# Two attentions and a mixture of experts in one kernel: small operations spread over the slots, and two expert tiles per slot at the end

**Profiler page.** The page is one execution under the profiler, slowest core; times in us unless marked ns, Lnnn a source line. Parts: engine busy times, 40 slices in busy tenths (PEclk is TensorE's granted clock), DMA queues, the critical chain, the costliest instruction groups (busy, mean ns, idle before and its releaser), DMA issues.

```text
span 1128.8 us, 23068 instructions
## 1 busy us (share of the span) xinstructions
PE 896.6 (79%) x6688; PEld 711.4 (63%) x6688; DVE 765.3 (68%) x2197; ACT 607.8 (54%) x2662; POOL 544.6 (48%) x594
## 2 busy tenths in 40 slices
PE   4998988889798888888988898879987655767552
PEld 3676766666576666677877687667766433556441
DVE  4566677777777777677777777787877664553442
ACT  3676775767576677566755676556654431310100
POOL 2236345645664664456434652477654565220232
PEclk8899999989899999799999999999999955885976
DMA  9971200310120021033423342134532313344552
GB/s 288 290 203 38 73 20 2 96 36 18 38 81 19 13 67 59 8 107 115 150 74 92 107 140 82 53 99 150 153 112 81 118 51 101 92 133 141 163 158 72
DMA packets 129580, 109.93 MB, mean 97 GB/s; under 512 B 15088, under 2 KB 115312, under 8 KB 129456
## 3 DMA queue, kind: packets, MB, share of 16 engines
q1 hardware_dynamic: 125360, 100.05, 30.3%
q0 software_dynamic: 4096, 8.40, 2.6%
HBM read 64.89 MB, written 43.52 MB: 96 GB/s over the span
## 4 chain that ended last, share of the span: by engine, by line
PE 40%; DVE 24%; issue 13%; ACT 10%; POOL 7%; DMA 4%; SPq 2%; DVEq 0%; POOLq 0%
ACT p_b L819 4%; PE ps_tt L524 4%; PE ps_px L690 4%; ACT p_a L808 3%; DVE nmax_a L908 3%; PE ps_wo L562 3%; PE ps_sa L450 3%; DVE pt_b L932 3%; DVE nmax_b L915 3%; PE ps_ob L588 3%; PE ps_tt L549 2%; PE ps_oa L575 2%; PE ps_sa L452 2%; PE ps_sa L451 2%; PE ps_ga L450 2%
## 5 line engine op out<-in xcount | busy, mean ns | idle before, releaser
L1239 POOL TENSOR_TENSOR p_a<-p_a,rden_a 128x512 f32<-128x512 f32 x128 | 133.1, 1040 | 332.7 <-DVE rden_a L938 332.5
L819 ACT ACTIVATE p_b<-ps_sb,nmax_b 128x128 f32<-128x128 f32 x512 | 182.4, 387 | 57.5 <-DVE nmax_b L915 49.4
L808 ACT ACTIVATE p_a<-ps_sa,nmax_a 128x128 f32<-128x128 f32 x512 | 180.6, 367 | 40.5 <-DVE nmax_a L908 39.4
L1246 POOL TENSOR_TENSOR p_b<-p_b,rden_b 128x512 f32<-128x512 f32 x128 | 133.1, 1040 | 71.8 <-DVE rden_b L944 71.2
L798 ACT ACTIVATE v_a<-ps_oa 128x256 f32<-128x256 f32 x128 | 49.0, 383 | 135.5 <-PE ps_oa L452 135.2
L819 ACT ACTIVATION_READ_ACCUMULATOR p_b<-ps_sb,nmax_b 128x1 f32 x512 | 116.8, 228 | 0.0
L950 DVE TENSOR_TENSOR g_lo<-ps_ga,g_hi 128x512 fp32r<-128x512 f32 x128 | 87.6, 684 | 39.5 <-ACT g_hi L827 38.7
L524 PE MATMUL ps_tt<-ident,p_a 128*128 128x128 f32 x512 | 80.4, 280 | 40.3 <-DVE ctx_lo L956 17.2
L549 PE MATMUL ps_tt<-ident,p_b 128*128 128x128 f32 x512 | 86.1, 295 | 32.1 <-DVE pt_a L924 27.7
L1331 POOL DMA_INDIRECT eg<-srt,idx x64 | 62.0, 968 | 93.7 <-DMA srt<-eo 68.3
L808 ACT ACTIVATION_READ_ACCUMULATOR p_a<-ps_sa,nmax_a 128x1 f32 x512 | 105.6, 206 | 0.0
(11 more groups left out here) (200 smaller groups left out, 2324.8 us busy)
## 6 DMA issues: line engine op xcount, KB each, us to landing
wst<-in_w_moe SPq DMA_DIRECT2D x92, 384.0 KB, 3.2
srt<-zeros SPq DMA_DIRECT2D x16, 1024.0 KB, 9.3
kqs<-kq_hi SPq DMA_DIRECT2D x32, 256.0 KB, 2.4
q_stk<-kqs SPq DMA_DIRECT2D x64, 96.0 KB
k_diag<-kqs SPq DMA_DIRECT2D x128, 48.0 KB
rows<-srt SPq DMA_DIRECT2D x92, 64.0 KB, 1.9
srt<-eo SPq DMA_DIRECT2D x92, 64.0 KB, 2.3
kqs<-kq_lo SPq DMA_DIRECT2D x32, 128.0 KB, 2.3
```

The lines of the kernel that those rows point to most:

```text
L808: a = act.activation(p_a[:, u % 2, h, :], sa[:, tok(h)], ACT.Exp, bias=nmax_a[:, u % 2, h:h + 1], accum_out=den_a[:, u % 2, h:h + 1])
L819: a = act.activation(p_b[:, w % 2, h, :], psb[:, tok(h)], ACT.Exp, bias=nmax_b[:, w % 2, h:h + 1], accum_out=den_b[:, w % 2, h:h + 1])
L1239: pool.tensor_tensor(p_a[:, u % 2], p_a[:, u % 2], rden_a[:, u % 2, :].unsqueeze(2).to_broadcast([P, Q4, P]), ALU.mult).then_inc(pna_done, 1)
L1246: pool.tensor_tensor(p_b[:, w % 2], p_b[:, w % 2], rden_b[:, w % 2, :].unsqueeze(2).to_broadcast([P, Q4, P]), ALU.mult).then_inc(pnb_done, 1)
```

**Timings so far.**

- time, median of 3 runs: 1128.02 us (1125.57 to 1128.68)
- profiled execution, its own time: 1130.55 us
- its span: 1128.8 us
- TensorE matmul, weight load: 896.6 us (79%), 711.4 us (63%)
- VectorE: 765.3 us (68%)
- ScalarE: 607.8 us (54%)
- GpSimd: 544.6 us (48%)
- mean granted TensorE clock: 0.903
- matmul busy, 200 to 600 us: 350.16 of 400 us
- matmul busy, 1020 to 1060 us: 25.24 of 40 us

**Computes.**

```python
x = x + cross_attention(layernorm(x), ctx)      # 16 heads of 64, ctx is 128 x 96 per sequence
h = layernorm(x, ln1)
x = x + causal_attention(h, wq, wk, wv, wo, bo) # 16 heads of 8
h = layernorm(x, ln2)
scores = h @ gate_w                             # 8 experts, top 2, softmax over the two
out_e = (silu(h @ w1[e]) * (h @ w2[e])) @ w3[e] # hidden width 256
x = x + sum over the two chosen e of weight_e * out_e
```

**Change tried.**

- The phases become (0, 1, 2, 3), (4, 5, 6) and (7): 39 + 31 + 15 = 85 tiles. The first tile comes at slot 97. In slots up to 131 every second slot has a tile, 18 in all; from slot 132 on each slot has two (67 tiles, the last in slot 166).
- The last stage's tiles use eight buffers for rows and weights, and four for results, which lie where `g_hi`, `g_lo` and `hat_hi` were; the program waits once for the first attention to end. Three buffers served all tiles before.
- SyncE reads the expert and the block number of a tile once each, and the store uses the register again. Before, the store read the block number anew.
- In the last stage ScalarE, not VectorE, copies the down-projection's result out of PSUM.
- VectorE's chains of dependent small operations (statistics, top two, ranks, the tile list) are cut into steps that stand in different places of a slot, or in the slots behind it.
- For groups 1 to 7, ScalarE copies the transposed context and the normalised input to `wide_f`, and GpSimd splits them into high and low parts; GpSimd also makes `hb_lo` and applies the first normalisation.

```diff
             def load_tile(i):
...
-                if i >= BUFS:
-                    sp.wait_ge(hmt_done, i - BUFS + 1)
-                sp.dma_start(rows[:, i % BUFS, :], srt[p][bass.ds(n, 1)].rearrange("n p d -> p (n d)")).then_inc(rows_in[i % BUFS], 16)
+                block_no[i] = n
+                prior = i - BUFS if not in_tail[i] else i - RING if i - RING >= T0 else -1
+                if i == T0:
+                    sp.wait_ge(sa_done, NU)
+                if prior >= 0:
+                    sp.wait_ge(hmt_done, prior + 1)
+                sp.dma_start(rows_of(i), srt[p][bass.ds(n, 1)].rearrange("n p d -> p (n d)")).then_inc(landed(i, "rows")[0], 16)
...
             def store_tile(i):
-                n = sp.value_load(tl[0:1, 1, i:i + 1], min_val=0, max_val=blocks_of[tile_phase[i]] - 1)
                 sp.wait_ge(eo_done, i + 1)
-                sp.dma_start(srt[tile_phase[i]][bass.ds(n, 1)].rearrange("n p d -> p (n d)"), eo[:, i % 2, :]).then_inc(
+                sp.dma_start(srt[tile_phase[i]][bass.ds(block_no[i], 1)].rearrange("n p d -> p (n d)"), eo_of(i)).then_inc(
...
 (TensorE's slot)
                 values(s)
+                for i in early_in(up_slot, s - 1):
+                    down(i)
+                for i in early_in(turn_slot, s):
+                    turn(i)
+                for i in late_in(up_slot, s, 0):
+                    up(i)
+                for i in late_in(turn_slot, s, 0):
+                    turn(i)
                 transposes_a(s - 1, s)
                 keys(s + KEYS_AHEAD)
                 output_a(s - 2)
...
+                transposes_b(s - 1 - OFF_B, s)
+                for i in downs_in(s, 0):
+                    down(i)
+                misc(s)
+                for i in early_in(up_slot, s):
+                    up(i)
+                for i in late_in(up_slot, s, 1):
+                    up(i)
+                for i in late_in(turn_slot, s, 1):
                     turn(i)
                 context_a(s - 1)
                 context_b(s - 1 - OFF_B)
                 extra(s)
+                for i in downs_in(s, 1):
+                    down(i)
...
 (ScalarE)
+            def late_copy(i):
+                act.wait_ge(dn_done, i + 1)
+                if i - EO_RING >= T0:
+                    act.wait_ge(*stored(i - EO_RING))
+                act.activation(eo_of(i), down_bank(i), ACT.Copy).then_inc(eo_done, 1)
...
                 for g, n in extra_in(s, "hat"):
...
+                        act.wait_ge(wide_lo, 2 * g - 1)
+                        act.activation(wide_f[:], tt[:], ACT.Copy).then_inc(ex_free, 1)
...
 (VectorE's slot, its first third)
-                for i in tiles_in(up_slot, s - 1):
+                max_a(s)
+                top_index(s, False)
+                weight_sum(s)
+                list_counts(s - 2, False)
+                list_expert(s - 3, False)
+                max_b(s - OFF_B)
+                for i in late_in(up_slot, s - 1, 1):
                     gated(i)
-                max_a(s)
-                max_b(s - OFF_B)
                 extra(s - 1)
+                place_base(s)
+                index_f32(s, False)
+                weight_recip(s)
+                list_sums(s - 2, False, (0,))
+                list_skipped(s - 3, False)
                 pt_copy_a(s - 1)
-                if s > X_STATS:
-                    norm_next(s)
+                apply_first(s)
+                next_stats(s)
...
 (GpSimd)
+            def split_wide(s):
+                for kind, hi, lo, m, rows in (("ctx", ctx_hi, ctx_lo, 1, DE), ("hat", hat_hi, hat_lo, 0, P)):
+                    for g, n in extra_in(s, kind):
+                        if g == 0:
+                            continue
+                        wide = wide_f[0:rows, :] if kind == "ctx" else wide_f[:].rearrange("p (b q) -> p b q", b=NB)
+                        pool.wait_ge(ex_free, extra_no(kind, g, 0))
+                        pool.tensor_copy(hi[:, g % 2], wide).then_inc(wide_hi, 1)
+                        pool.wait_ge(wide_hi, 2 * g - m)
+                        pool.tensor_tensor(lo[:, g % 2], wide, f32(hi[:, g % 2]), ALU.subtract).then_inc(wide_lo, 1)
+                for g, n in extra_in(s, "hb"):
+                    cols = slice(2 * P * n, 2 * P * n + 2 * P)
+                    pool.wait_ge(hbh_done, HALVES * g + n + 1)
+                    pool.tensor_tensor(hb_lo[:, cols], hb_f[:, cols], f32(hb_hi[:, cols]), ALU.subtract).then_inc(hbl_done, 1)
...
                 root_2(s)
+                apply_a(s)
+                split_wide(s - 1)
                 normalise_a(s)
...
-PHASES = ((0, 1, 2), (3, 4), (5, 6), (7,))
+PHASES = ((0, 1, 2, 3), (4, 5, 6), (7,))
```

More of the change, by code:

```diff
@@ L81, in build @@
     in_tail = [up_slot[i] > A_END for i in range(NT)]
+    T0 = in_tail.index(True)
     turn_slot = [up_slot[i] - in_tail[i] for i in range(NT)]
+    down_at = [(up_slot[i], 1) if up_half[i] == 0 and up_slot[i] <= B_END else
+               (up_slot[i] + 1, up_half[i] if up_slot[i] > B_END else 0) for i in range(NT)]
+    load_slot = [turn_slot[i] - (1 if i in tile0 and in_tail[i] else 2) for i in range(NT)]
+    for i in range(1, NT):
+        load_slot[i] = max(load_slot[i], load_slot[i - 1])
+    store_slot = [down_at[i][0] + down_at[i][1] if in_tail[i] else up_slot[i] + 2 for i in range(NT)]
     gather_slot = {}
@@ L95, in at_slot, with rank_slot, ranks_at, early_in @@
         return g if left == 0 and 0 <= g < NG else None
+    def rank_slot(g, n):
+        return UNITS * g + GATE[n] + (RANK_AFTER if later(g) else RANK_AFTER_LAST)
+    def ranks_at(s):
+        return [(g, n) for g in range(NG) for n in range(HALVES) if rank_slot(g, n) == s]
     def tiles_in(slots, s):
         return [i for i in range(NT) if slots[i] == s]
+    def early_in(slots, s):
+        return [i for i in tiles_in(slots, s) if not in_tail[i]]
+    def late_in(slots, s, half):
+        return [i for i in tiles_in(slots, s) if in_tail[i] and up_half[i] == half]
+    def downs_in(s, half):
+        return [i for i in range(NT) if in_tail[i] and down_at[i] == (s, half)]
     misc_items = []
@@ L110, in build @@
                     extra_items.append((s, kind, g, n))
+        extra_items += [(s, "rank", g, n) for g, n in ranks_at(s)]
     def misc_before(s):
@@ L321, in build @@
             sem("dn_done"), sem("eo_done"))
-        eo_stored = [[sem(f"eo_stored{p}_{i}") for i in range(2)] for p in range(len(phases))]
+        late_rows_in, late_wts_in = [sem(f"late_rows_in{i}") for i in range(RING)], [sem(f"late_wts_in{i}") for i in range(RING)]
+        eo_stored = [[sem(f"eo_stored{p}_{i}") for i in range(4)] for p in range(len(phases))]
         place_step, list_step = sem("place_step"), sem("list_step")
@@ L664, in turn @@
             def turn(i):
-                pe.wait_ge(rows_in[i % BUFS], 16 * (i // BUFS + 1))
+                pe.wait_ge(*landed(i, "rows"))
                 if in_tail[i]:
@@ L883, in split_qk, with x_stats @@
                 d.then_inc(qkwl_done, 1)
-            def norm_next(s):
-                if (g := at_slot(s, X_STATS)) is not None:
+            def x_stats(g, b):
+                if b == 0:
                     dve.wait_ge(x_landed, 16 * (g + 1))
-                    for b in range(NB):
[L889 to L900, removed]
+                dve.bn_stats(st_a[:, b, :], x_in[:, g % 2, b, :]).then_inc(sta_done, 1)
@@ new lines, in x_moments, with x_variance, norm_first @@
+            def x_moments(g, b):
+                dve.wait_ge(sta_done, NB * g + b + 1)
+                dve.nop(nofuse=True)
+                d = dve.bn_aggr(mv_a[:, b, :], st_a[:, b, :])
+                if b == NB - 1:
+                    d.then_inc(mva_done, 1)
+            def x_variance(g):
+                dve.wait_ge(mva_done, g + 1)
+                dve.tensor_scalar(ve_a[:], mv_a[:, :, 1], EPS, None, ALU.add).then_inc(vea_done, 1)
+            def norm_first():
+                for b in range(NB):
+                    x_stats(0, b)
+                for b in range(NB):
+                    x_moments(0, b)
+                x_variance(0)
@@ L901, in norm_next, with apply_first, next_stats @@
+            def apply_first(s):
+                if s == X_APPLY:
+                    dve.wait_ge(rsa_done, 1)
+                    for b in range(NB):
+                        d = dve.tensor_scalar(ha[:, b, :], x_in[:, 0, b, :], mv_a[:, b, 0:1], rs_a[:, b:b + 1],
                                               ALU.subtract, ALU.mult)
                     d.then_inc(ha_done, 1)
+            def next_stats(s):
+                for b in range(NB):
+                    if (g := at_slot(s, X_STATS - NB + 1 + b)) is not None and g > 0:
+                        x_stats(g, b)
@@ L904, in max_a, with next_moments, next_variance @@
+            def next_moments(s):
+                for b in range(NB):
+                    if (g := at_slot(s, X_STATS - NB + 1 + b)) is not None and g > 0:
+                        x_moments(g, b)
```

(143 more changed lines are left out.)

343 lines of the change are left out of this document (184 added, 159 removed).

**Outcome.** The changed kernel took 1038.81 us (median of 4 runs, 1037.0 to 1041.9) against 1128.35 us (median of 4 runs) for the kernel before.

The account below looks back on a forecast made before the run. The prediction took slot work to bound the main stage, then TensorE in shared slots and SyncE's queue for later tiles: 832 + 148 + 90 + 25 = 1095 us, lowered slightly to 1090 us, range 1055 to 1122.

Parts of the forecast that it names:

- A tile in the main stage costs 1.1 us, so 35 fewer save 38 us: Main stage: 18 tiles lie there where 53 did; at about 1.1 us a tile this was to save 38 us.
- The spreading saves 0.15 us a slot, 20 us: Main stage: shorter VectorE chains and splits on GpSimd take some 0.15 us from each of 128 slots, 20 us.
- instead of 832: End of the main stage: near 890 us before, forecast near 832 us after the 38 and 20 us savings.
- the forecast's sum of 1095: Whole kernel: 832 + 148 + 90 + 25 = 1095 us, before going slightly lower to 1090 us.
- SyncE paces the tiles of the last stage, at 2.8 us each: Last stage: one register load fewer saves SyncE 0.45 us of 3.28, leaving 2.8; sixteen slots of two tiles take 90 us.
- Shared slots take 7.8 us, by TensorE's work: Last stage, slots still carrying the second attention: two tiles, 5.4 us, plus its matmuls, about 2.4; 19 slots are 148 us.
- the end, from the last tile's gate to the last store: Kernel's end: ten blocks left to gather and add, some 25 us where the end took 20.
- the forecast had 263: From the main stage's end on: the forecast's terms of 148, 90 and 25 us together.
- The strongest way to the other side: Shared slots take 10 us and GpSimd's splits delay normalising, eating the 20 us: about 1150 us; no chance of its own given.

**Why the prediction was wrong.**

The main cause of the measured gain is the spreading of VectorE's small operations, with the splits handed to GpSimd. With the routing, the statistics and the splits gathered on VectorE again and all else kept, the kernel took 1085.0 us instead of 1038.8: 46 us of the 90. What was done to the last stage (tiles in pairs, more buffers, one read of the block number instead of two, ScalarE's copy) is worth about as much, 228.0 us with 42 tiles against 275.2 us with 39 before, but the tiles moved into that stage gave it all back.

In the traces the sum is this, over the main stage (from VectorE's maximum in slot 22, where the second attention starts, to that in slot 127, where the first ends) and the last stage, which follows it:

| part | main stage | last stage |
|---|---|---|
| another order of a tile's operations in a slot, three tiles fewer there | -20 us | |
| spreading | -50 us | +3 us |
| pairs, buffers, two register reads, ScalarE's copy | | -47 us |
| 32 tiles moved out of the slots up to 131 (25 more behind them, seven fewer in all) | -29 us | +50 us |
| together | -98 us | +6 us |

Each line is the difference of two kernels, one profiled execution of each: the kernel before, 730.3 and 275.2 us; the changed kernel with the spreading taken back and the tiles in their old slots, 710.7 and 228.0; with the tiles alone in their old slots, 661.1 and 230.8; the changed kernel, 632.1 and 281.3. How the -47 us divide over their four parts was not measured; with the third register read alone put back into the changed kernel, its 67 late tiles cost 32 us more.

Point by point:

- "A tile in the main stage costs 1.1 us, so 35 fewer save 38 us" was nearly right. The slot counts that it quotes give 1.0 us; slots 78 to 127 against slots 38 to 78 give 7.59 - 6.49 = 1.10. In the changed kernel with the tiles in their old slots the price was 6.83 - 5.88 = 0.95 us, and 32 fewer saved 29 us.
- "The spreading saves 0.15 us a slot, 20 us" is the step that failed. It measured 45 to 50 us over 105 slots, 0.43 to 0.47 us a slot. The forecast gave it as an estimate with no row behind it. The busy times before, with TensorE's matmuls busy 350.16 of 400 us, do not show what it was worth; the waits of single slots do. Before, in a slot with routing, the chain of routing steps held VectorE for 2.3 us in a row while finished scores waited; then TensorE stood still for 3.12 us until VectorE had split the context behind it. In slots 38 to 78 TensorE waited 11.9 us for VectorE's copy `pt_a` and 9.4 us for the context split; in the changed kernel it was 2.3 us and nothing. The slots around the routing took 7 to 10 us where a plain one took 5.3, and they could be read off before: the slot times repeat with period 16.
- The gain would be larger without what the spreading brought with it. The routing's results came two slots later, so GpSimd's writes of sorted rows moved from slots 44 and 45 to 47 and 48, just ahead of a normalisation that TensorE waits for: that wait grew from 1.53 to 3.33 us, and one slot in 16 went from 7.4 to 9.2 us. Over 105 slots that is at most some 12 us, an estimate: 105/16 times 1.85 us.
- The sum had no term for the new order inside a slot. It is worth about 20 us, nearly all in slots with a tile; some 3 us of it are the three tiles fewer, at 1.1 us each. Where on the engines the rest comes from is open.
- With both, slot 132, from which the last stage was counted, came at 786 us instead of 832. That is 46 us of the 60 us between the forecast's sum of 1095 and the profiled span of 1035.2.
- "SyncE paces the tiles of the last stage, at 2.8 us each" held. Behind the second attention a tile took 2.9 us, and SyncE's queue waited 3.1 us in 100. A third register read put back cost 0.48 us a tile (0.45 was forecast) and 28 us in all.
- "Shared slots take 7.8 us, by TensorE's work" was too long by 1, and the cause was another: slots 132 to 149, which carry the second attention and two tiles each, took 6.75 us, with TensorE's clock at 0.94 where the rows behind the forecast had 0.72, and a third register read per tile made them 7.65 us, so SyncE paces these too. Nineteen such slots are 128 us where 148 were forecast; the end, from the last tile's gate to the last store, took 35 us where 25 were. The errors partly cancel: 249.5 us from slot 132 on, and the forecast had 263.
- The strongest way to the other side, shared slots of 10 us and splits on GpSimd that eat the gain, did not come about. The shared slots took 6.75 us, and with the splits back on VectorE the kernel was 13 us slower. A delay of GpSimd's normalising did come, by the writes of sorted rows; with the splits back on VectorE the wait for it stayed (9.2 us in slots 38 to 78, against 9.4).

The clock has a part in the gain that no run separates. Over the 105 slots its mean was 0.96 before, 0.97 after and 0.95 with the spreading taken back. In slots 38 to 78 it was 0.92 before and 0.97 after, and there the same matmuls were busy 223.45 and 212.85 us, 10.6 us of the 23 us gained. The clock fell to its lower level, 1.2 GHz, at stops of TensorE: before, from 352.6 to 356.0 us, behind the stop of 3.12 us that ended at 351.04; after, from 272.6 to 279.4 us, at the end of the stop of 3.33 us for the normalised rows. The last stage's clock was 0.75 before and 0.83 with the spreading taken back and the tiles in their old slots, so the -47 us hold a part of the clock's too.

The sign of moving the tiles is the largest thing that the forecast did not ask about. A tile costs 0.9 us in the main stage (29.2/32, up to slot 132), and 51.6/25 = 2.1 us in the last stage, where SyncE takes 2.2 us of queue time to load one. By the forecast's own prices, 1.1 us saved and 2.8 us paid for a tile, the move was a loss already; it never set the two against each other. With the tiles in their old slots and everything else of the change, the kernel took 1015.4 us, 23 us less than with the whole change. The Trainium skill's page "DMA: Bandwidth & Descriptors", section "Issuing engines are not separate DMA queues", calls the time that a sequencer needs to start a DMA usually small relative to the DMA itself. For one transfer the trace agrees: an issue took 0.33 us, and a tile's rows landed 2.4 us and its weights 3.5 us after theirs, in the median. In one queue the issues and register reads add up all the same: from 900 to 1000 us the DMA engines were busy 0.72 of the time, while SyncE's queue hardly paused. The same page, section "Latency and other measured facts", gives a floor of about 600 ns for a `tensor_load`. Here the measured cost is lower: the third register read, which the trace shows as such a load and its bounds, cost the queue 0.48 us a tile where it was put back.

**What to carry to other kernels.**

Look for the slots that are longer than the rest, not only at busy shares: a chain of 0.2 us operations in an in-order queue can hold up whatever large stands ready behind it. Cutting such chains into steps between the large operations, and handing some splits to another engine, gave 46 us here. The length of a chain is not its price: gathering the routing alone put some 13 chains of 2.3 us back into 105 slots, and that stage grew by 14 us. Ask also what a later result will collide with: the spread routing put GpSimd's writes ahead of a normalisation that TensorE waits for, 3.33 us instead of 1.53. Before work is moved to another stage, ask what one piece of it costs in each: a tile that added 0.9 us among other work cost 2.1 us where the issuing queue set the pace. In that queue count register reads as well as transfers.

**What the runs showed of the hardware that was not expected.**

Two register reads with their bounds took 1.1 us of SyncE's queue, half of the 2.17 us of queue time that loading a tile's 448 KB took, and a third one added 0.48 us a tile. Undoing parts is not additive in the slots: gathering the routing made five positions of the 16 longer by 0.7 to 2.5 us and three shorter by 0.9 to 2.6; in the one that lost most, GpSimd's writes no longer stood ahead of the normalisation, and TensorE's waits for it fell from 9.4 to 3.0 us over 40 slots.
